# A gated recurrence of 1024 steps: input products accumulated straight into the banks of the recurrent sums, filler passes on TensorE

**Profile.** One profiled execution on the slowest core, in us unless ns is written; L12 is line 12 of the kernel. 1 busy time (PEld: TensorE's weight loads), 2 busy tenths in 40 slices (PEclk: granted clock), 3 DMA queues, 4 the chain that ended last, 5 costly groups with the idle time before them and its releaser, 6 DMA issues.

```text
span 2215.4 us, 157451 instructions
## 1 busy us (share of the span) xinstructions
PE 2051.5 (93%) x62504; PEld 1946.0 (88%) x62504; DVE 2071.1 (93%) x17974; ACT 1294.3 (58%) x8721; POOL 332.4 (15%) x785
## 2 busy tenths in 40 slices
PE   8999999999999999999999999999999999999997
PEld 8888888888888888888888888888888888888886
DVE  8999999999999999999999999999999999999998
ACT  5555555555555555555555555555555555555555
POOL 3111111111111111111111111111111111111110
PEclk9999999999999999999999999999999999999996
DMA  1000000000000000000000000000000000000000
GB/s 56 24 23 14 24 19 18 23 14 23 24 14 23 14 24 24 14 24 23 14 23 14 23 24 14 23 22 16 23 14 24 23 14 24 14 23 24 14 19 13
DMA packets 20748, 45.74 MB, mean 21 GB/s; under 512 B 2608, under 2 KB 2608, under 8 KB 20016
## 3 DMA queue, kind: packets, MB, share of 16 engines
q1 hardware_dynamic: 19584, 35.66, 4.9%
q10 hardware_dynamic: 432, 0.02, 0.0%
HBM read 18.89 MB, written 16.78 MB: 16 GB/s over the span
## 4 chain that ended last, share of the span: by engine, by line
DVE 47%; PE 39%; ACT 8%; issue 6%; DMA 0%; POOLq 0%; DVEq 0%
PE set_bank L347 39%; DVE aux_bank L532 15%; DVE aux_bank L542 14%; ACT aux_bank L417 8%; DVE arg_s L542 6%; DVE aux_s L542 4%; DVE hist L479 4%; DVE hist L485 3%; PE in_bank L301 0%; PE set_bank L310 0%; DVE wh_rest L462 0%; DMA wz_whole<-wz_dram 0%; DVE wz_part L467 0%; DVE wz_rest L462 0%; DVE zpart L508 0%
## 5 line engine op out<-in xcount | busy, mean ns | idle before, releaser
L347 PE MATMUL set_bank<-hist,wh_part 128*128 128x24 bf16 x49152 | 1404.9, 173 | 145.8 <-DVE hist L485 2.0
L347 PEld LDWEIGHTS set_bank<-hist,wh_part 128*128 128x128 bf16 x49152 | 1306.4, 96 | 243.9 <-DVE hist L485 243.4
L417 ACT ACTIVATE aux_bank<-aux_bank 128x8 f32<-128x8 f32 x3072 | 497.7, 162 | 868.5 <-DVE aux_bank L532 868.5
L532 DVE TENSOR_REDUCE aux_bank<-set_bank 128x8 f32<-128x24 f32 x3072 | 588.8, 192 | 136.7 <-PE set_bank L347 122.6
L301 PE MATMUL in_bank<-xpart,wz_part 128*128 128x128 bf16 x9072 | 669.6, 217 | 0.0
L485 DVE TENSOR_TENSOR hist<-hist 128x8 f32<-128x8 f32 x4092 | 613.5, 160 | 0.0
L479 DVE TENSOR_TENSOR hist<-hist 128x8 f32<-128x8 f32 x4092 | 584.3, 163 | 0.0
L301 PEld LDWEIGHTS in_bank<-xpart,wz_part 128*128 128x128 bf16 x9072 | 516.0, 96 | 0.2
L542 DVE TENSOR_TENSOR_SCAN aux_bank<-aux_bank,zu 128x16 f32<-128x16 f32 x2048 | 393.0, 192 | 0.0
L423 ACT ACTIVATE hist<-aux_bank 128x8 f32<-128x8 f32 x2048 | 356.1, 174 | 0.0
L256 POOL TENSOR_TENSOR zpart<-zpart 128x128 f32<-128x128 f32 x504 | 200.8, 398 | 861.6 <-DVE zu L489 442.3
(11 more groups left out here) (34 smaller groups left out, 228.7 us busy)
## 6 DMA issues: line engine op xcount, KB each, us to landing
xpart<-x_dram SPq DMA_DIRECT2D x64, 256.0 KB, 3.1
y_dram<-ybuf SPq DMA_DIRECT2D x64, 256.0 KB, 2.1
wz_whole<-wz_dram SPq DMA_DIRECT2D x4, 256.0 KB, 4.4
wh_whole<-wh_dram SPq DMA_DIRECT2D x4, 256.0 KB, 5.9
alpha_s<-alpha_dram ACTq DMA_DIRECT2D x1, 2.0 KB, 3.1
hist<-h_dram ACTq DMA_DIRECT2D x1, 16.0 KB, 3.7
bias_s<-bias_dram ACTq DMA_DIRECT2D x1, 2.0 KB, 4.5
```

Of the source, the lines that this page charges most:

```text
L347: mm = pe.matmul(part_sets(j), w_block("h", w, j, k), upper(hist[:, before, :, cols(k)]), start=False, stop=(i == FINAL[j]), skip_group_ch ...
L417: nc.scalar.activation(gate_pairs(j)[:, 1::2], aux[j][:, SUM_AT:SUM_AT + B], ACT.Sigmoid)\
L532: dve.tensor_reduce(aux[j][:, SUM_AT:SUM_AT + B], part_sets(j).rearrange("p a c -> p c a"), AX.X, ALU.add).then_inc(pre_sum[j], 1)
```

**Starting point.**

| | before |
|---|---|
| median of 3 runs | 2220.03 us |
| profiled execution | 2217.4 us, span 2215.4 us |
| mean granted TensorE clock | 0.989 |
| PE, PE weight loads, busy | 2051.5 us (93%), 1946.0 us (88%) |
| DVE busy | 2071.1 us (93%) |
| ACT, POOL busy | 1294.3 us (58%), 332.4 us (15%) |
| chain that ended last | DVE 47%, PE 39%, ACT 8%, issue 6% |
| DMA | 45.74 MB, mean 21 GB/s |

**Task.**

```python
# x (8, 1024, 512) float32, cond_1024 (8, 512), W (512, 1024), b (512,), alpha (512,)
D = h_t.shape[-1]
Wh = W[:, :D]
Wz = W[:, D:]
leak = 1.0 - alpha

def step(h, z_t):
    gate = jax.nn.sigmoid(h @ Wh.T + z_t @ Wz.T + b)
    h_new = jnp.tanh(h * leak + gate * z_t)
    return (h_new, h_new)
_, hs = jax.lax.scan(step, h_t, jnp.swapaxes(z, 0, 1))
# the output is x + swapaxes(hs, 0, 1), with z = x and h_t = cond_1024
```

**Patch.** The eight PSUM banks become two per chunk, one for each parity of the block of 16 steps. Each holds three sets of 16 x 8 columns, the gate's sum, the gate pairs and the scan's result. The input products accumulate in set 0 of the other parity's bank, and the recurrent passes add their 24 columns, 8 in each set at the step's place, so the copy out of in_bank, its splits in three and the identity passes go; the bias moves into the sigmoid. TensorE's passes with the first two weight parts read the upper halves of the float32 arrays with a stride instead of packed bf16 copies. The splits of x move from VectorE to GpSimd, VectorE's padding is planned anew, and TensorE gets fillers (results used by nothing): four narrow ones in every step, and nine wide ones in each of the last block's steps, which have no product.

```diff
-    REFILL, EDGE, BEFORE, LATE, MOST = 128, 63, 43, (4, 5, 6, 7, 8), 12
-    def splits_x(step):
-        return BLK // 4 <= step % BLK < 3 * BLK // 4 and step < T - 2 * BLK
-    def dve_size(step):
-        q, r = divmod(step % BLK, PIECE)
-        return 18 + (splits_x(step) and (1 + (q == 2 or r == 0)))
+    REFILL, EDGE, BEFORE, DVE_STEP, LATE, MOST = 128, 63, 31, 18, (4, 5, 6, 7, 8), 6
     def dve_pads():
-        def late(step, place):
-            count = 0
-            while True:
-                count += (EDGE - place) % REFILL in LATE
-                place += dve_size(step)
-                step += 1
-                if step == T or not splits_x(step):
-                    return count
         out, place = [], BEFORE
         for step in range(T):
-            n = 0 if splits_x(step) else min(range(MOST), key=lambda n: (late(step, place + n), n))
+            n = next(n for n in range(MOST) if (EDGE - place - n) % REFILL not in LATE)
             out.append(n)
-            place += n + dve_size(step)
+            place += n + DVE_STEP
         return out
-    SUM_AT, GATE_AT, ARG_AT, AUX_COLS = 0, B, 3 * B, 5 * B
+    SET = BLK * B
+    SUM_AT = PARTS * SET
+    GATE_AT = SUM_AT + B
+    ARG_AT = GATE_AT + 2 * B
...
-        set_bank = [pb(f"set_bank{j}") for j in chunks]
-        aux = [aux_s if j == 1 else pb(f"aux_bank{j}") for j in chunks]
-        in_bank = pb("in_bank")
+        bank = [[pb(f"bank{parity}{j}") for j in chunks] for parity in range(2)]
...
-        def part_sets(j):
-            return set_bank[j][:, 0:PARTS * B].rearrange("p (a c) -> p a c", a=PARTS)
-        def gate_pairs(j):
-            return aux[j][:, GATE_AT:GATE_AT + 2 * B]
-        def arg_pairs(j):
-            return arg_s[:, :] if j == CH - 1 else aux[j][:, ARG_AT:ARG_AT + 2 * B]
+        def part_sets(slot, j):
+            parity, s = divmod(slot, BLK)
+            return bank[parity][j][:, 0:PARTS * SET].rearrange("p (a t c) -> p a t c", a=PARTS, t=BLK)[:, :, s, :]
+        def gate_sum(slot, j):
+            return bank[slot // BLK][j][:, SUM_AT:SUM_AT + B]
+        def gate_pairs(slot, j):
+            return bank[slot // BLK][j][:, GATE_AT:GATE_AT + 2 * B]
+        def arg_pairs(slot, j):
+            return arg_s[:, :] if j == CH - 1 else bank[slot // BLK][j][:, ARG_AT:ARG_AT + 2 * B]
         def w_block(m, w, j, k):
-            return w_part[m][:, w, j, k * P:(k + 1) * P]
+            at = slice(k * P, (k + 1) * P)
+            return w_third[m][:, j, at] if w == PARTS - 1 else upper((w_whole, w_rest)[w][m][:, j, at])
...
+            def split_x(at, a, count):
+                before = at(a - 1)
+                pool.tensor_tensor(at(a), before, upper(before), ALU.subtract)\
+                    .then_inc(x_rest if a == 1 else x_split, count)
+            pool.wait_ge(loaded_x[1], 16)
+            for k in chunks:
+                for a in (1, 2):
+                    if a == 2:
+                        pool.wait_ge(x_rest, BLK + PIECE * (k + 1))
+                    split_x(lambda a: xpart[:, 1, a, :, cols(k)], a, PIECE)
...
+            SPLITS = {4: (1, 0), 5: (1, 1), 6: (1, 2), 8: (1, 3), 9: (2, 0), 10: (2, 1), 12: (2, 2), 13: (2, 3)}
...
-                    if r == 0 and has_block(last, parity, 1):
-                        pool.wait_ge(in_full, now + BLK + 4)
-                        split_input(1 - parity, q, 1)
-                    if r == 1 and has_block(last, parity, 1):
-                        pool.wait_ge(in_rest, now + BLK + 3)
-                        split_input(1 - parity, q, 2)
+                    if splits:
+                        a, piece = SPLITS[s]
+                        if s == min(SPLITS):
+                            pool.wait_ge(loaded_x[parity], dmas + 32)
+                        if a == 2:
+                            pool.wait_ge(x_rest, now - s + 2 * BLK + PIECE * (piece + 1))
+                        steps = slice(piece * PIECE, (piece + 1) * PIECE)
+                        split_x(lambda a: xpart[:, parity, a, steps, :], a, PIECE)
...
-            def multiply_input(bank, parity, j, k):
+            def multiply_input(parity, j, k):
                 for w in range(PARTS):
                     for a in range(PARTS):
-                        mm = pe.matmul(bank[:, 0:BLK * B], w_block("z", w, j, k),
+                        mm = pe.matmul(bank[parity][j][:, 0:SET], w_block("z", w, j, k),
                                        upper(xpart[:, parity, a, :, cols(k)]),
-                                       start=(k == w == a == 0), stop=(k == CH - 1 and w == a == PARTS - 1))
+                                       start=(k == w == a == 0), stop=False, skip_group_check=True)
                 mm.then_inc(in_mm, 1)
-            def open_step(slot):
-                parity, s = divmod(slot, BLK)
+            def multiply_state(slot, j, k, w):
+                return pe.matmul(part_sets(slot, j), w_block("h", w, j, k),
+                                 upper(hist[:, (slot - 1) % BODY, :, cols(k)]),
+                                 start=False, stop=False, skip_group_check=True)
+            pe.wait_ge(aux_clear, 2 * CH)
+            pe.wait_ge(warm_ready, 1)
+            for _ in range(WARM_UP):
+                pe.matmul(bank[1][0][:, 0:P], warm[:], warm[:], start=True, stop=True, skip_group_check=True)
+            def fill(parity, at, width):
+                pe.matmul(bank[parity][0][:, at:at + width], warm[:], warm[:, 0:width],
+                          start=False, stop=False, skip_group_check=True)
+            pe.wait_ge(x_split, BLK)
+            for j in chunks:
+                pe.wait_ge(w_split["z"], j + 1)
+                for k in chunks:
+                    multiply_input(0, j, k)
+            def first_step():
                 for j in chunks:
-                    pe.matmul(part_sets(j), ident[:], upper(zpart[:, parity, s, :, cols(j)]),
-                              start=True, stop=False, skip_group_check=True)
-            pe.wait_ge(ident_ready, 1)
-            for _ in range(WARM_UP):
-                pe.matmul(in_bank[:, 0:P], ident[:], ident[:], start=True, stop=True)
-            for n in range(CH + 1):
-                parity, j = divmod(n, CH)
-                if parity == 0:
-                    pe.wait_ge(w_part01, j + 1)
-                    pe.wait_ge(w_part2["z"], j + 1)
-                if j == 0:
-                    pe.wait_ge(x_split, BLK * (parity + 1))
-                for k in chunks:
-                    multiply_input(in_bank if parity else set_bank[j], parity, j, k)
-            pe.wait_ge(in_split, BLK)
-            open_step(0)
-            pe.wait_ge(w_part01, 2 * CH)
-            pe.wait_ge(w_part2["h"], CH)
+                    pe.wait_ge(w_split["h"], j + 1)
+                    for k in chunks:
+                        if j == 0:
+                            pe.wait_ge(h_split[k], 1)
+                        for w in range(PARTS):
+                            mm = multiply_state(0, j, k, w)
+                    mm.then_inc(gate_mm[j], 1)
+            def step(s_body, now):
+                arrived = 0
+                for i, (j, k, w) in enumerate(PASSES):
+                    if k == arrived:
+                        arrived += 1
+                        pe.wait_ge(h_split[k], now + 1)
+                    elif k == w == 0:
+                        pe.wait_ge(h_full[j], now)
+                    mm = multiply_state(s_body, j, k, w)
+                    if i == FINAL[j]:
+                        mm.then_inc(gate_mm[j], 1)
             def emit(t, dmas, last):
                 for s_body in range(BODY):
                     parity, s = divmod(s_body, BLK)
-                    before = (s_body - 1) % BODY
                     now = t + s_body
-                    arrived = 0
-                    for i, (j, k, w) in enumerate(PASSES):
-                        if k == arrived:
-                            arrived += 1
-                            pe.wait_ge(h_split[k], now + 1)
-                        mm = pe.matmul(part_sets(j), w_block("h", w, j, k), upper(hist[:, before, :, cols(k)]),
-                                       start=False, stop=(i == FINAL[j]), skip_group_check=True)
-                        if i == FINAL[j]:
-                            mm.then_inc(gate_mm[j], 1)
-                    j, k, ahead = input_product(s)
-                    if has_block(last, parity, ahead):
-                        if k == 0:
-                            pe.wait_ge(in_full, now + BLK + 4)
-                            if j == 0:
-                                pe.wait_ge(x_split, now + CH + 2 * BLK)
-                        multiply_input(in_bank, (parity + ahead) % 2, j, k)
-                    if not (last and s_body == BODY - 1):
-                        if s == BLK - 1:
-                            pe.wait_ge(in_split, now + 1 + BLK)
-                        for j in chunks:
-                            pe.wait_ge(pre_sum[j], now + 1)
```

(267 more changed lines are left out.)

**Forecast.** The prediction took a nearly unchanged chain of waits, 2.14 us a step over 1024 steps, as the bound. With -4 us at the start, -1.4 at the end and chunk 1 near 0, about -5.5 us gave 2214.5 us, range 2203 to 2226.

**Outcome.** Change in run time: +4.8%.

The changed kernel takes 2326.16 us (median of 4 runs, 2325.55 to 2326.4) against 2219.98 us before: ratio 1.0475, 95% interval 1.0462 to 1.0488. It is slower by 106 us; forecast was 2214.5 us. The profiled execution has a span of 2324.5 us against 2215.4.

A forecast was written before the change was run, and what follows sets the result against it.

The forecast's parts named there:

- the list of what lies on the path: Step's chain of waits: 26 recurrent passes, chunk 0's sum, sigmoid and scan, then VectorE until TensorE restarts; 2.14 us.
- the change hardly alters the loop: Step loop, one dependence loop repeated 1024 times: the change was said to leave its 2.14 us steps nearly the same.
- its sum: Whole kernel: gains at the start and in the last steps, chunk 1's cost likeliest near 0; about -5.5 us.
- The strongest way to the other side: TensorE's strided weight loads: 53 ns against 26 a pass would add some 0.85 us a step; slower overall had 0.21.
- removing the product's copies and identity passes and moving VectorE's input splits buys nothing inside a step: Step loop: this work stands nowhere in the chain of waits, so removing or moving it gains nothing by itself.
- chunk 1's move to PSUM: Chunk 1's scan in the chain: 0.09 us becomes 0.11; expected 0 to 0.01 us a step, 0 to +10 us.
- the wide fillers keep the clock: Last 20 steps, without product and at halved clock: nine wide fillers hold the clock, -1.4 us.
- The start: Before the loop: input splits ready at about 17 us, step 1 near 18.2 instead of 22.22, so -4 us.

**Why the prediction was wrong.**

**The cause.** The forecast was 2214.5 us (2203 to 2226), the time 2326.16 us. The change gives the loop's four sigmoids a bias operand, one value per partition, which they did not have. A sigmoid of 128x8 on a bank takes 162 ns without it and 242 ns with it. The loop is one chain of waits, 1024 steps long, and each step waits for two of the four, those of chunks 0 and 3, so a step went from 2.14 to 2.25 us. It was shown from both sides. The changed kernel with only the operand taken off (and the bias with it) takes 2215.14 us against 2219.21 before. The kernel before with only the bias moved from its copy to its sigmoids takes 2327.82 us, more than the whole change.

**The step that failed: the list of what lies on the path.** The forecast followed the bias's old place, the copy out of the product's bank, and rightly found it off the path; it did not follow the bias to its new place. It said that the change hardly alters the loop, and its sum has no term for longer sigmoids: nothing, where the traces show 0.109 us a step, 111 us in all. The diff has the new argument in plain sight, and the trace of before held a hint of the price. Two forms of ScalarE's work on 128x128 elements stood there, the copy out of the bank with a bias and the plain copy of x (durations in ns as minimum/median/maximum):

```profile
L382 ACT ACTIVATE zpart<-in_bank,bias_s x252: 348/349/368, 17.9 to 2168.0; 128x128 f32<-128x128 f32 x126
```

```profile
L389 ACT COPY zu<-xpart x105: 290/292/296, 101.6 to 991.5; 128x128 f32<-128x128 f32 x105
```

The plain copy reads other memory, so the two differ in more than the operand. Their gap of 57 ns, if it is the operand's, is an estimated 58 us over 1024 steps, ten times what the forecast gave the whole change. The Trainium skill, "ScalarE: Activation LUTs", section "What ACT_TABLE_LOAD costs", states about 93 ns for each pointer operand of 128 by 1. The runs agree roughly: 80 ns at 8 columns, 91 ns at 128 (349 to 258 ns, when the copy lost its bias).

**Why 109 and not 80 ns a step.** The chain passes the sigmoid of chunk 0 first: it is the first to be ready, and the scan behind it opens the stretch in which VectorE works without a pause. With the operand on chunk 0 alone the kernel takes 2293.34 us, 0.077 us a step. Before that stretch ends, VectorE has to make the scan of chunk 3, since the split of chunk 0, on which TensorE waits, stands behind it in VectorE's order; that scan starts 0.02 us after the sigmoid of chunk 3 ends. With the operand on chunk 3 alone the kernel takes 2296.36 us, 0.079 us a step. Both together cost less than their sum, 0.109, since with a late scan of chunk 0 the sum and sigmoid of chunk 3 come sooner behind it. In the changed kernel that sum's piece in the chain is 0.07 us, with chunk 3's operand alone 0.13; the sigmoid of chunk 3 starts 0.31 us after the scan of chunk 0 in the one and 0.35 in the other. No run isolated this overlap; that it is the whole reason is read from the chains and not shown.

**The strongest way to the other side was the wrong one.** The forecast feared that reading two thirds of the weights with a stride would slow the loads and end near 3000 us (its own 0.85 us a step over 1024 steps make 870 us, so about 3090). It does not: 26 passes take 0.83 to 0.84 us in the chain with strided weights and 0.83 with packed ones, and a weight load's mean is 97 ns against 96. The Trainium skill, "TensorE: Matmul & The Clock Gate", section "Weight-path perf modes — Fast Weight Load (FWL) and DoubleRow", says that a fast weight load reads its columns packed or strided. The traces agree with that. The danger lay in ScalarE, which was idle for 42% of the span. That share said nothing about its latency.

**What held.** That removing the product's copies and identity passes and moving VectorE's input splits buys nothing inside a step: up to 2168 us a step without the operand is 2.141 us long (from 19.5 to 2167.4 us, 1003 steps), and before it was 2.139 (from 22.6 to 2166.3, 1002 steps). That chunk 1's move to PSUM costs little: the scans of chunks 1 and 2 take 0.20 us in the chain in both, and the 0.002 us a step, 2 us in all, lie within the 0 to 10 us forecast. That the wide fillers keep the clock: 1.00 in the last block with them, 0.50 without. With the operand aside, the sum: the kernel gained 4.1 us (2219.21 to 2215.14), where 5.5 was forecast; the interval, 2.0 to 6.2 us, holds that. That the time itself lies within 0.7 us of 2214.5 is partly luck, since the kernel before was 0.8 us faster in those runs than in the ones that the forecast started from.

**Held in direction, missed in size.** The start was to give 4 us, with VectorE's splits of the weights as what the first steps wait for and step 1 at about 18.2 us. TensorE began step 1 at 19.31 us, and at 22.22 before, so it gave 2.9. In the trace after, the chain at the start runs through TensorE's first 144 product passes (start us, us, what):

```profile
7.43 9.84 PE bank L280 x144
```

Two things were late. The first weights landed 0.7 us later (4.42 for 3.69 us; 4.02 to 4.42 in the traces of all kernels made from the changed one), and the first input products ran at half the usual pace. Here are lines of the timeline after (start us, us, engine, line, what):

```profile
4.42 0.69 DVE L426 TENSOR_TENSOR wz_rest<-wz_whole 128x512 f32<-128x512 f32 x1 [3.35 <-DMA wz_whole<-wz_dram]
...
8.24 0.36 PEld L280 LDWEIGHTS bank<-xpart,wz_whole 128*128 128x128 bf16 x3
...
12.14 0.21 PEld L280 LDWEIGHTS bank<-xpart,wz_rest 128*128 128x128 bf16 x3
```

Three loads take 0.36 us at 8.24 us and 0.21 at 12.14. TensorE had stood idle for 2.73 us ahead of the first product, and the first 10 to 11 groups of three ran so, each about 0.32 us after the last in place of 0.17, an estimated 1.6 us. The granted clock was 0.50 from 8 to 10 us in this trace, but in the one without the operand the same pace stands beside a clock of 1.00, so its cause stays open. In the trace without operand and fillers the groups came 0.17 us apart from the second on, the chain ran through VectorE's splits, and step 1 began at 18.30 us, as forecast.

**What to carry to other kernels.**

When work moves onto an instruction of a dependence loop, price what the instruction itself becomes: an operand more on a 162 ns sigmoid was 80 ns, times 1024 steps. Follow each thing that a change removes from one place to where it turns up again, and ask of that place whether the chain of waits runs through it; 91 ns saved in a copy off the path was worth nothing, and 80 ns on each of two sigmoids on it cost 0.109 us a step. An engine that is idle for 42% of the span can still set the time, when each step waits for its latency.

**What the runs showed of the hardware.**

- The bias operand costs 80 ns at 8 columns whether the data lies in PSUM (162 to 242 ns) or in SBUF (210 to 291 ns), and 91 ns at 128 columns (258 to 349 ns).
- Two delays on one chain need not add up: 0.077 and 0.079 us a step, each alone, made 0.109 together.
- With 48 narrow and nine wide passes a step the granted clock was 1.00, although TensorE then stood idle for some time in every step (busy for 8.74 of 10 us); with the 48 narrow ones alone it was 0.50. At 0.50 a step grew by only 0.07 us, of which 0.05 lie in the 26 passes of the chain (0.88 us in place of 0.83).
- In a bank that also holds TensorE's sums in other columns the sigmoid takes no longer: 162 ns, every one of 4096 times. By the kernel's order TensorE writes to other banks while a sigmoid runs, so both in one bank at the same moment is not shown.
